# A post-norm decoder layer on eight cores: FFN products in plain fp32 by expert and tile, cross maxima in halves

## What was changed

In the FFN the splits of `w1` and `x2` go, the hidden layer is one plain fp32 product for each half of the hidden units, and there are 16 items, one for each tile and expert. There are four `relu` and `sq` buffers of 256 columns where there were three of 512, and three PSUM banks for the expert outputs where there were two. VectorE squares the first eight items and ScalarE the other eight. The cross scores by query are issued in two halves of two heads, each with its own reduce and its own release. The lists of TensorE, ScalarE, VectorE and GpSimd are rewritten.

```diff
-        w1_hi = sb("w1_hi", [P, E * HID], F32R)
-        w1_lo = sb("w1_lo", [P, E * HID], F32R)
...
-        relu = sb("relu", [P, 3, 2 * T])
-        sq = sb("sq", [P, 3, 2 * T])
+        relu = sb("relu", [P, RELU_BUFS, HID])
+        sq = sb("sq", [P, RELU_BUFS, HID])
...
-        ps_expert = (ps_score[:, 3, :], ps_key[:, 0, :])
+        ps_expert = (ps_score[:, 3, :], ps_key[:, 0, :], ps_key[:, 1, :])
...
-            split_w1(0)
             layer_norm(1)
-            split_w1(1)
...
-            def scores_by_query(u):
+            def scores_by_query(u, half=None):
...
                 if u.cross:
-                    pe.wait_ge(kc_stacked, NG)
+                    pe.wait_ge(kc_stacked, u.j + 1)
+                    pe.wait_ge(max_read, OWN_UNITS + 2 * (u.n - OWN_UNITS - 1) + half + 1 if u.n > OWN_UNITS else OWN_UNITS)
...
-                for g in range(G):
+                for g in range(2 * half, 2 * half + 2) if u.cross else range(G):
...
             def hidden(n):
...
                 for c in range(2):
                     w = slice(i.e * HID + c * P, i.e * HID + (c + 1) * P)
-                    out = ps_hidden[n % len(ps_hidden)][:, c * i.width:(c + 1) * i.width]
-                    mm(out, w1_hi[:, w], x2_hi[:, i.rows], start=True, stop=False)
-                    mm(out, w1_lo[:, w], x2_hi[:, i.rows], start=False, stop=False)
-                    if n in (0, BOTH) and c == 0:
-                        pe.wait_ge(x2_lo_done, i.tiles[-1] + 1)
-                    last = mm(out, w1_hi[:, w], x2_lo[:, i.rows], start=False, stop=True)
+                    last = mm(ps_hidden[n % len(ps_hidden)][:, c * P:(c + 1) * P], w1[:, w], x2T[:, i.rows],
+                              start=True, stop=True)
...
-                    copy(x2_hi[:, cols], ps_x[:, 0:P]).then_inc(x2_hi_done, 1)
                     copy(x2T[:, cols], ps_x[:, 0:P]).then_inc(x2_read, 1)
...
+            def maxima(u, half=None):
+
+                if u.cross:
+                    dve.wait_ge(score_full, OWN_UNITS + 2 * (u.n - OWN_UNITS) + half + 1)
+                    v.tensor_reduce(out=neg_max[:, u.n, 2 * half * MAX_STEP:2 * (half + 1) * MAX_STEP:MAX_STEP],
+                                    in_=ps_score[:, 2 * half:2 * half + 2, 0:u.keys], axis=AX.X, op=ALU.max,
+                                    negate=True).then_inc(max_read, 1)
+                    if half:
+                        turn_maxima(u)
+                    return
```

The tail of TensorE's list, as it is rewritten:

```diff
-            hidden(1)
+            hidden(2)
+            hidden(3)
             turn_ctx(3)
+            hidden(4)
             expert_out(0)
             project_out(3)
-            hidden(2)
-            hidden(3)
             expert_out(1)
-            hidden(4)
-            turn_x(3)
             expert_out(2)
             expert_out(3)
-            gate_logits(1)
             hidden(5)
             hidden(6)
             hidden(7)
-            hidden(8)
-            hidden(9)
+            turn_x(3)
             expert_out(4)
             expert_out(5)
+            hidden(8)
             expert_out(6)
+            gate_logits(1)
+            hidden(9)
             hidden(10)
...
```

More of the change, by code:

```diff
@@ L79, with __init__ @@
 class Item:
[L82 to L97, removed]
+    def __init__(self, n):
+        self.n, self.e, self.t = n, n % E, n // E
+        self.rows = slice(self.t * P, (self.t + 1) * P)
+        self.squared_by = SQUARED_BY[n]
+        self.squares = SQUARED_BY[:n + 1].count(self.squared_by)
+SQUARED_BY = "vvvvvvvvaaaaaaaa"
+ITEMS = [Item(n) for n in range(QT * E)]
+RELU_BUFS = 4
 PROB_BUFS = 10
@@ L229, in decoder_layer @@
         h_full, relu_done, y_full, acc_done = sem("h_full"), sem("relu_done"), sem("y_full"), sem("acc_done")
-        sq_by_v, sq_by_a = sem("sq_by_v"), sem("sq_by_a")
+        squared = {engine: sem(f"squared_by_{engine}") for engine in sorted(set(SQUARED_BY))}
         stored = sem("stored")
@@ L293, in _, with after_spreads @@
             pool.wait_ge(one_set, 5)
+            spread, whole = 0, None
+            def after_spreads():
+                if spread:
+                    pool.wait_ge(q_spread_done, spread)
             def inv_std(m):
+                nonlocal whole
                 pool.wait_ge(ln_var, m + 1)
+                after_spreads()
                 pool.tensor_tensor(rstd[:, m, :], var_eps[:, m, :], minus_half[:, :], ALU.pow).then_inc(ln_rstd, 1)
+                whole = ln_rstd, m + 1
             def spread_own(j):
+                nonlocal spread
                 if j == 0:
@@ L310, in spread_own @@
                     pool.tensor_scalar(out, q.bitcast(F32), 1.0, 0.0, ALU.mult, ALU.add).then_inc(q_spread_done, 1)
+                spread = G * (j + 1)
             def spread_cross(u):
+                nonlocal spread
+                if whole:
+                    pool.wait_ge(*whole)
                 pool.wait_ge(q_stacked, u.batches)
@@ L322, in spread_cross @@
                         .then_inc(q_spread_done, 1)
+                spread = G * u.spread
             def layer_norm(m):
+                nonlocal whole
                 inv_std(m)
@@ L329, in layer_norm @@
                                    ALU.mult).then_inc(x_normed, 1)
+                whole = x_normed, m + 1
             def causal(u):
+                nonlocal whole
+                after_spreads()
                 n = u.chunk0
@@ L337, in causal, with square @@
                                    pattern=[[ROW, P // ROW], [0, G], [1, ROW]], channel_multiplier=-1).then_inc(masked, 1)
[L339 to L346, removed]
+                whole = masked, u.n + 1
+            def square(n):
+                nonlocal whole
+                i = ITEMS[n]
+                pool.wait_ge(relu_done, n + 1)
+                if n >= RELU_BUFS:
+                    pool.wait_ge(y_full, n - RELU_BUFS + 1)
+                after_spreads()
+                h = relu[:, n % RELU_BUFS, :]
+                pool.tensor_tensor(sq[:, n % RELU_BUFS, :], h, h, ALU.mult).then_inc(squared[i.squared_by], 1)
+                whole = squared[i.squared_by], i.squares
             own, cross = UNITS[:OWN_UNITS], UNITS[OWN_UNITS:]
@@ L581, in expert_out @@
                 i = ITEMS[n]
-                pe.wait_ge(sq_by_a if i.by_act else sq_by_v, i.squares)
+                pe.wait_ge(squared[i.squared_by], i.squares)
                 if n == 0:
                     pe.wait_ge(w2_in, 16 * len(W2_AFTER))
-                if n >= 2:
-                    pe.wait_ge(acc_done, ITEMS[n - 2].combined)
+                if n >= len(ps_expert):
+                    pe.wait_ge(acc_done, n - len(ps_expert) + 1)
                 else:
                     pe.wait_ge(exp_done, ALL_CHUNKS)
[L589 to L593, removed]
+                for c in range(2):
+                    last = mm(ps_expert[n % len(ps_expert)][:, 0:D], sq[:, n % RELU_BUFS, c * P:(c + 1) * P],
+                              w2[:, i.e, c, :], start=(c == 0), stop=(c == 1))
                 last.then_inc(y_full, 1)
@@ L652, in _ @@
             project_q_cross(0, 1)
-            values(own[5], 0)
             values(own[5], 1)
-            scores_by_query(cross[0])
+            scores_by_query(cross[0], 0)
+            scores_by_query(cross[0], 1)
             values(own[6], 0)
             values(own[6], 1)
-            turn_outputs(own[4])
             values(own[7], 0)
             values(own[7], 1)
+            turn_outputs(own[4])
             turn_outputs(own[5])
@@ L663, in _ @@
             turn_outputs(own[7])
-            scores_by_query(cross[1])
+            scores_by_query(cross[1], 0)
+            scores_by_query(cross[1], 1)
             turn_ctx(1)
@@ L668, in _ @@
             scores_by_key(cross[0], 1)
-            scores_by_query(cross[2])
+            scores_by_query(cross[2], 0)
+            scores_by_query(cross[2], 1)
             scores_by_key(cross[0], 2)
@@ L692, in _ @@
             scores_by_key(cross[2], 3)
+            values(cross[1], 2)
+            values(cross[1], 3)
+            scores_by_key(cross[3], 0)
+            scores_by_key(cross[3], 1)
             values(cross[2], 0)
             values(cross[2], 1)
-            scores_by_key(cross[3], 0)
-            scores_by_key(cross[3], 1)
-            scores_by_query(cross[5])
             values(cross[2], 2)
             values(cross[2], 3)
+            scores_by_query(cross[5], 0)
+            scores_by_query(cross[5], 1)
             scores_by_key(cross[3], 2)
-            turn_outputs(cross[0])
             scores_by_key(cross[3], 3)
@@ L706, in _ @@
             scores_by_key(cross[4], 0)
-            scores_by_query(cross[6])
+            scores_by_key(cross[4], 1)
             values(cross[3], 3)
-            scores_by_key(cross[4], 1)
+            scores_by_query(cross[6], 0)
+            scores_by_query(cross[6], 1)
+            scores_by_key(cross[4], 2)
+            turn_outputs(cross[0])
+            scores_by_key(cross[4], 3)
             turn_outputs(cross[1])
```

(126 more changed lines are left out.)

133 lines of the change are left out of this document (50 added, 83 removed).

## The program it belongs to

```python
x = layernorm(x + self_attention(x))          # 256 tokens x 128, 16 heads of 8, latent k/v (32), causal
x = layernorm(x + cross_attention(x, ctx))    # 512 context tokens
x = layernorm(x + moe(x))
def moe(x, Wg, W1, W2):                       # 8 experts, hidden 256, top 2
    probs = softmax(x @ Wg)
    top_w, top_i = top_k(probs, 2); top_w /= sum(top_w) + 1e-8
    combine = sum(one_hot(top_i) * top_w)
    h = square(relu(einsum('td,edh->teh', x, W1)))
    return einsum('te,ted->td', combine, einsum('teh,ehd->ted', h, W2))
```

## The kernel as it stood

| | |
|---|---|
| time, median of 3 (range) | 89.89 us (89.63 to 91.88) |
| profiled execution: its time, span of the core shown | 90.17 us, 88.2 us |
| spans of the 8 cores | 84.5 to 88.2 us |
| mean granted TensorE clock of the cores | 0.947 to 0.995 |
| TensorE matmuls busy | 79.2 us (90%) |
| VectorE, ScalarE, GpSimd busy | 58.8, 48.5, 39.3 us |
| chain that ended last | PE 70%, DVE 9%, DMA 7%, issue 5%, ACT 4% |

### One profiled run, no edit

How to read it: one execution, slowest core, us unless ns; L and a number is a source line. 1 busy time by engine, 2 the same in 40 slices (tenths; PEclk the granted TensorE clock), 3 DMA queues, 4 the chain that set the end, 5 groups by cost and what they waited for, 6 DMA issues and landing times.

```text
span 88.2 us, 2081 instructions; the slowest of 8 cores (84.5 to 88.2 us)
## 1 busy us (share of the span) xinstructions
PE 79.2 (90%) x737; PEld 52.4 (59%) x737; DVE 58.8 (67%) x131; ACT 48.5 (55%) x113; POOL 39.3 (45%) x88
## 2 busy tenths in 40 slices
PE   4999999999798898579999999999999999999910
PEld 1325777344364564235555665467797999999800
DVE  5912887696977169948267997995028887455461
ACT  2313648376437862235186986989894246972500
POOL 7993878733334566689902768942000110000220
PEclk9999999999999999955589999999999999999995
DMA  1998000053440000124040400000000000000002
GB/s 8 235 198 280 10 1 1 1 135 112 120 104 17 0 7 4 56 69 119 5 119 7 111 9 0 1 1 8 0 7 0 0 0 0 0 0 7 0 0 59
DMA packets 3017, 4.00 MB, mean 45 GB/s; under 512 B 928, under 2 KB 1440, under 8 KB 3008
## 3 DMA queue, kind: packets, MB, share of 16 engines
q1 hardware_dynamic: 2816, 3.79, 16.7%
q10 hardware_dynamic: 192, 0.08, 0.3%
HBM read 3.71 MB, written 0.13 MB: 44 GB/s over the span
## 4 chain that ended last, share of the span: by engine, by line
PE 70%; DVE 9%; DMA 7%; issue 5%; ACT 4%; POOLq 1%; POOL 1%; SPq 0%
PE ps_key L433 16%; PE ps_u L455 11%; DMA q_spread<-max_rows 7%; PE ps_score L416 6%; PE ps_score L400 5%; DVE neg_max L1038 4%; PE ps_key L592 3%; PE ps_score L592 3%; PE ps_score L577 3%; PE ps_score L574 3%; ACT probs L793 2%; PE ps_key L541 2%; PE ps_score L573 2%; PE ps_u L476 2%; PE ps_key L555 2%
## 5 line engine op out<-in xcount | busy, mean ns | idle before, releaser
L1038 DVE TENSOR_REDUCE neg_max<-ps_score 128x4 fp32r<-128x2048 f32 (+2 forms) x16 | 26.0, 1625 | 6.8 <-PE ps_score L416 5.0
L793 ACT ACTIVATE probs<-ps_key 128x512 f32<-128x512 f32 x44 | 24.7, 596 | 9.0 <-PE ps_key L433 8.1
L433 PE MATMUL ps_key<-q_spread,k_cross 128*128 128x512 f32 x32 | 14.6, 515 | 0.9 <-DMA q_spread<-max_rows 0.9
L298 POOL TENSOR_TENSOR rstd<-var_eps,minus_half 128x1 f32<-128x1 f32 x6 | 3.4, 559 | 25.2 <-DVE var_eps L1060 25.2
L321 POOL TENSOR_SCALAR q_spread<-q_cross 32x128 fp32r<-32x128 f32 x32 | 9.3, 291 | 8.2 <-DVE q_cross L1014 5.0
L455 PE MATMUL ps_u<-probs,v_cross 128*32 128x128 f32 x256 | 10.3, 295 | 0.0
L336 POOL TENSOR_SCALAR_AFFINE_SELECT probs<-probs 128x512 f32<-128x512 f32 x8 | 5.8, 727 | 8.6 <-ACT probs L793 8.6
L433 PEld LDWEIGHTS ps_key<-q_spread,k_cross 128*128 128x128 f32 x32 | 6.2, 214 | 4.7 <-ACT probs L793 2.1
L455 PEld LDWEIGHTS ps_u<-probs,v_cross 128*32 128x32 f32 x256 | 6.8, 116 | 3.2 <-issue 2.1
L870 ACT ACTIVATE relu<-ps_score 128x256 f32<-128x256 f32 (+1 forms) x13 | 5.5, 432 | 4.6 <-PE ps_score L577 4.2
L310 POOL TENSOR_SCALAR q_spread<-q_own 32x256 fp32r<-32x256 f32 x16 | 6.4, 398 | 2.9 <-DVE q_own L1006 1.4
(11 more groups left out here) (130 smaller groups left out, 140.5 us busy)
## 6 DMA issues: line engine op xcount, KB each, us to landing
w<-w_dram SPq DMA_DIRECT2D x8, 256.0 KB, 3.3
cross_pack<-cross_pack_dram SPq DMA_DIRECT2D x1, 384.0 KB, 6.4
x_pack<-x_pack_dram SPq DMA_DIRECT2D x1, 256.0 KB, 4.2
ctxT_in<-ctx_dram SPq DMA_DIRECT2D x1, 256.0 KB, 5.3
w_k_cross<-w_k_cross_dram SPq DMA_DIRECT2D x1, 256.0 KB, 5.5
q_spread<-max_rows SPq DMA_DIRECT2D x16, 2.0 KB, 1.6
tok_pack<-tok_pack_dram SPq DMA_DIRECT2D x1, 196.0 KB, 6.4
x_pack<-x_pack_dram SPq DMA_DIRECT2D x1, 144.0 KB, 3.4
```

The lines of the kernel that those rows point to most:

```text
L433: mm(ps_key[:, KEY_BANK[s], :], (k_cross if u.cross else k_own)[:, u.j, u.order[c] * P:(u.order[c] + 1) * P], q_spread[:, u.t, u.j, :], st ...
L793: nc.scalar.activation(probs[:, s % PROB_BUFS, :], ps_key[:, KEY_BANK[s], :], ACT.Exp, scale=SCALE)\
L1038: v.tensor_reduce(out=neg_max[:, u.n, 0:ROW:MAX_STEP], in_=ps_score[:, :, 0:u.keys], axis=AX.X, op=ALU.max, negate=True).then_inc(max_read, 1)
```

## A guess before measuring

The prediction took TensorE to bound the kernel where the change acts: 89.9 - 1.6 (hidden products) - 0.2 (splits, copies) - 0.5 (halved maxima) + 0.2 (stalls) - 0.2 (clock) = 87.6 us, range 85.9 to 89.8.

## On the chip

The kernel now needs 3.9% less time.

The changed kernel takes 86.23 us (median of 4 executions, 85.82 to 86.55), with 90.75 us for the kernel before beside it (89.63 to 91.88). The ratio is 0.9605, 95% interval 0.953 to 0.968: 3.6 us less on 89.9. That is faster, as forecast, and more so than the 87.6 us predicted.

What follows compares the result with a forecast made beforehand.

Steps and rivals of the forecast that it cites:

- FFN term: Hidden layer of the FFN: matmul time on TensorE falls from 8.8 to 7.2 us, 1.6 us saved.
- The FFN bounds the end, and each TensorE instruction costs its start: End of the FFN: removed TensorE time shortens the kernel; a hidden item falls from 0.67 or 0.71 to 0.45 us.
- VectorE has slack for the three more squares: FFN: VectorE squares eight items instead of five, about +0.6 us, within some 4 us of slack.
- The way to the other side: Cross stage: VectorE becomes the limit, 1.2 us of added maxima and stalls reach TensorE, 90.3 us; no separate chance given.
- Halved maxima shrink TensorE's idle time in the cross stage by 0.5 us: Start of the cross stage: TensorE's idle time, 1.6 of 12 us, shrinks by perhaps 0.5 us.
- Stalls of new orders, 0.2 us: Rewritten engine orders: stalls add 0.2 us to the forecast time.
- Clock regained, 0.2 us: Cross stage, mean clock 0.72 on the core shown: less idle time ahead may spare some loss, counted as 0.2 us.
- GpSimd's splits count for little: Ahead of the hidden layer: dropping GpSimd's w1 splits, x2's rounded copy and low part saves 0.1 to 0.3 us.

## Afterwards

### Why the prediction was right in its direction and its FFN term, and too small in all

The main cause of the measured 3.6 us is in two parts. The FFN's hidden layer issues fewer instructions on TensorE, worth 2 us on every core: with three fp32r products put back in the new order the end of the kernel, from the last cross values to the last norm, took 20.75 us against 17.4. The rest is clock that fewer cores lose, and it comes with the new order of the self-attention. With the new FFN alone, behind the old orders, the kernel took 89.55 us, and the mean of its eight cores was 1.4 us under that of the kernel before in the same series; with the new order of the self-attention added, and the cross attention left as it was, it took 87.09 us and the mean core was 3.4 us under. That this order works through TensorE's waits, behind which its clock falls, agrees with the traces but was not shown by itself.

The forecast of 87.6 us was 1.4 us too high, with the result 0.3 us inside the lower end of its range. Two of its terms were off, in opposite directions: 0.5 us for halved maxima that were not there, and 0.2 us for clock where about 1.6 us were. That the sum came as near as it did is luck to that extent.

**The FFN bounds the end, and each TensorE instruction costs its start: right.** The prediction gave a hidden item 0.45 us where it was 0.67 to 0.71, and 1.6 us in all. The stretch from the last cross values to the last norm fell from 19.8 to 17.4 us. One more hidden item of 0.45 us now runs ahead of it, so 1.9 to 2.0 us are saved; the forecast had 1.6 and 0.1 to 0.3 for the splits and copies. TensorE's gaps between its instructions in this stretch, 0.23 us before, are 0 after. That agrees with the timelines: four instructions in 0.44 us for an item after, six at 0.11 us each before.

**VectorE has slack for the three more squares: right.** TensorE has no gap in the tail after. (A square took 0.42 us, so three are 1.25 us and not 0.6; 0.6 comes out only if the two low parts of `x2`, 0.29 us each, are taken off.) The way to the other side, VectorE as the limit of the cross stage and 90.3 us, did not come: TensorE was busy 13.00 of 13 us there, VectorE 10.77.

**Halved maxima shrink TensorE's idle time in the cross stage by 0.5 us: wrong.** The reduce of a half takes 1.22 us, so two take 0.15 us more than a whole one of 2.29, as was estimated. But the gap between the first two units' maxima stayed (1.0 us where it was 0.7), and TensorE's gaps between the first cross score and the last cross values came to 1.7 to 1.8 us before and 1.8 after on cores at full clock (2.2 on one). With whole maxima in the changed kernel the time was 86.20 us, the same. The 0.5 us was read off the one core where the wait for the first cross row was long. TensorE's wait for that row on core 7 of the kernel before, from 33 to 62 us, and the row's transfer in the chain of that core:

```profile
PE ps_key L433 <- DMA q_spread<-max_rows: 0.9, 1, 0.9
...
35.11 2.84 DMA q_spread<-max_rows
```

On the seven other cores that wait was 0.3 us or less. After the change it is gone, and a wait of 0.8 us for masked exponentials of the self-attention stands ahead of it. With whole maxima in the changed kernel that one was there as well (0.9 us), so both belong to the new order and not to the halves.

**Stalls of new orders, 0.2 us: not seen.** The cross stretch grew from 31.8 to 32.2 us to 32.3 to 32.4 us on cores at full clock, which is no more than the hidden item of 0.45 us that it now holds.

**Clock regained, 0.2 us: this is the term that was mis-sized.** Of the 3.6 us some 2.0 are what cores at full clock gained, which leaves about 1.6 us. The term was looked for only from 35 us on, in the cross stage; what changed it lies in the self-attention, from 24 us on. There TensorE's list of before has a score by key that needs the fifth unit's row of maxima, with three turned outputs behind it that need nothing of it; two of them now go ahead. The row's transfer took its place among loads of `w1`; TensorE waited 0.1 to 1.2 us on six of eight cores before, and 1.72 us on the worst core with the new FFN alone, where the clock fell to half at 25.6 us. After the change this wait was 0.00 us on all eight profiled cores. At 28 us a wait of 0.45 us for an exponential went as well.

Most falls came later. In the 9 us ahead of the first cross score TensorE's idle time was 0.9 to 1.6 us in the kernels with the old order from 23 us on, and 0.6 to 0.7 us on 26 of 32 cores in those with the new one. Of the former four (the kernel before, the new FFN alone, the same with one score by key moved, and with only the first 17 us in the new order) 25 of 32 profiled cores fell to half clock between 34 and 40 us; of the latter four (the changed kernel, the same with whole maxima, the new FFN with the new order of the self-attention, and with that order from 23 us on only) 10 of 32.

No single wait decides it. Two cores of the kernel before waited 0.6 and 0.9 us for the row and kept full clock, as did one of the changed kernel with whole maxima that waited 0.7 us; and of the six cores that did not wait for the row when only the first 17 us were in the new order, all six fell between 35 and 38 us.

The metric is that of the slowest core, and so such losses count fully although many cores have none: over all executions the slowest core spanned 88.9 us on the mean before and 84.4 us after, the mean core 86.6 and 83.4. Cores whose mean clock was 0.983 or more spanned 85.1 and 83.1 us.

The Trainium skill, "TensorE: Matmul & The Clock Gate", section "What's actually happening", says that the array runs at 1.2 or 2.4 GHz by how busy it has been of late and that the point of change varies from run to run. The traces agree as far as they go: the granted clock is 0.5 or 1.0, many falls came behind waits, and cores of one execution with the same program and waits alike fell or did not.

**GpSimd's splits count for little: right for the old order, wrong for the new.** In the kernel before TensorE waited 0.4 us at most for the second tile's norm on cores at full clock. With the four splits put back unused into the changed kernel it took 88.73 us, 2.5 us more. The second tile's norm stood behind a split, TensorE waited 1.7 us for it on six of eight cores, and 39 of 40 cores lost clock. The new cross lists pay only where no split stands ahead of that norm.

**What stays open.** Which single line of the new order does it was not settled. Against the kernel before of the same series the mean core was 1.4 us less with the new FFN alone, 2.5 us with the one score by key moved behind two turned outputs (88.18 us), 2.2 us with the first 17 us in the new order (87.78 us), 2.8 us with the order from 23 us on (87.51 us) and 3.4 us with both, so the parts overlap and no one of them is the whole. How the row's transfer time depends on the loads beside it was not tried by itself. That waits bring the clock down was seen where they grew (the new FFN alone) and where one was added (the splits); no run added a wait on TensorE alone.

### What to carry to other kernels

Where TensorE is bound by instruction starts, count starts and not columns: here plain fp32 products of 128 columns, two instructions each, beat three fp32r ones, 0.45 against 0.67 us for a hidden item. In a kernel scored by its slowest core, look at every core's clock and waits, not at the slowest one's stage of interest alone: the 0.5 us forecast for the maxima came from a wait that was long on one core of eight, and putting work that needs nothing ahead of work that waits went with fewer falls of the clock, worth about 1.6 us here. Before an engine's work is put back or left in, ask what stands behind it in its queue, not whether that engine is busy.

### What the runs showed of the hardware that was not expected

A 2 KB transfer of a row took 1.6 us at the least, 2.5 us on the median and 4.7 us at the most of five beside loads of 256 KB. The view of the tile `q_spread` on core 1 of the kernel before, from 15 to 27 us:

```profile
DMA to landing us min/median/max: 1.6/2.5/4.7
```

The Trainium skill, "DMA: Bandwidth & Descriptors", section "Anatomy of one DMA — SWDGE (gpsimd) path", gives about 2.0 us for the fixed part of a transfer issued by GpSimd. These were issued by SyncE: the fastest, 1.6 us, is under that figure, the median of 2.5 us is over it and the slowest, 4.7 us, is more than twice as long.

A stretch at half clock cost less than half of its length, and not the same everywhere. With 6.8 us at half clock the part from the first cross score to the last cross values took 34.6 us on two cores of the changed kernel (from 35.3 us on), 2.2 us more than on its cores at full clock. In the kernel before it took 33.6 us on a core that fell at 35.4 us and 34.5 us on one that fell at 37.9 us, 1.6 and 2.5 us more than the 32.0 us of cores at full clock.
